# Scores and values in two row tiles of 64, keys written zero-padded from PSUM, weights staged in eight pieces

### What is the reference?

```python
def _L0_gnn_ref(x, Wqkv, bqkv, Wproj, bproj, adj):     # _L1_gnn_ref is the same
    b, n, e = x.shape                                   # 128, 64, 512
    h, dh = (H, e // H)                                 # 16, 32
    qkv = (x @ Wqkv + bqkv).reshape(b, n, 3, h, dh)
    qkv = jnp.transpose(qkv, (2, 0, 3, 1, 4))
    q, k, v = (qkv[0], qkv[1], qkv[2])
    mask = adj + jnp.eye(n, dtype=adj.dtype) > 0
    scale = 1.0 / jnp.sqrt(jnp.asarray(dh, dtype=x.dtype))
    scores = jnp.einsum('bhnd,bhmd->bhnm', q, k) * scale
    scores = jnp.where(mask[None, None], scores, jnp.finfo(scores.dtype).min)
    attn = jax.nn.softmax(scores, axis=-1)
    y = jnp.einsum('bhnm,bhmd->bhnd', attn, v)
    y = jnp.transpose(y, (0, 2, 1, 3)).reshape(b, n, e)
    return y @ Wproj + bproj
x = _layernorm(x + _L0_gnn_ref(x, L0..., adj), axis=-1)
x = _layernorm(x + _L1_gnn_ref(x, L1..., adj), axis=-1)
```

### What was edited?

Each score matmul contracts over 64 partitions (two heads) with 128 moving columns, in two row tiles, 64 a slot where there were 32; each attention-output matmul contracts over the 64 nodes of one graph, with 64 moving columns, again 64 a slot. ACT writes `k_x` directly from PSUM, in two passes for each key tile (one for each head of a row tile, with a scale of 0 or 1 by partition), and `k_t` and `build_kx` go. `p_t` is one transpose over 128 partitions. `ps_y` takes two PSUM banks, and the transposes of x share one bank with the projection (`ps_zt`), with a wait on the previous slot's residual addition. The early `keep_v` and `keep_next_xl` in every fourth slot go; they stand in the slot that they belong to. Weights are staged in eight pieces of 512 KB through three buffers of `[128, 4, 256]`, in place of one buffer of `[128, 4, 1024]`. The diff, cut to its core:

```diff
+RT = 2
+ROWS = P // RT
+HL = HG // RT
+STAGES = 3
+PIECES = 8
+K0, K1, Q0, Q1, V0, V1, P0, P1 = range(PIECES)
...
-        w_stage = sb("w_stage", [P, KT, 2 * E])
+        w_stage = [sb(f"w_stage{b}", [P, KT, E // 2]) for b in range(STAGES)]
...
-        k_t = [sb(f"k_t{b}", [P, KT, TOK]) for b in range(2)]
-        k_x = sb("k_x", [P, KT, HG, P])
+        k_x = [sb(f"k_x{b}", [P, KT, HL, TOK]) for b in range(2)]
+        half = sb("half", [P, HL])
+        b_kx = sb("b_kx", [P, LAYERS, HL, KT])
...
-        p_t = sb("p_t", [P, H, 2, NODES])
+        p_t = sb("p_t", [P, H, NODES])
...
-        ps_t = pb("ps_t", [P, KT * P])
-        ps_y = pb("ps_y", [P, E])
-        ps_z = pb("ps_z", [P, E])
+        ps_zt = pb("ps_zt", [P, E])
+        ps_y = pb("ps_y", [P, 2, E])
...
+        def stage_of(layer, piece):
+
+            n = layer * PIECES + piece
+            return n % STAGES, LOADED * (n // STAGES + 1)
+
+        def place(g, hh):
+
+            return (hh // HL) * (H // RT) + g * HL + hh % HL
...
+            def load_w(layer, piece):
+                at, _ = stage_of(layer, piece)
+                w = weights[layer][2 if piece in (P0, P1) else 0].rearrange("(t p) n -> p t n", p=P)
+                c = (piece % 2) * HALF_E + (E if piece in (K0, K1) else 2 * E if piece in (V0, V1) else 0)
+                sp.dma_start(w_stage[at][:], w[:, :, c:c + HALF_E]).then_inc(w_in[at], LOADED)
...
             def scores(par, p):
+                w = HL * NODES
                 for g in range(KT):
-                    for b in range(2):
-                        for nh in range(HALVES):
-                            r, n0 = Q * (HALVES * b + nh), p * P + b * NODES + nh * Q
-                            last = nc.tensor.matmul(
-                                ps_s[r:r + Q, g * HG * NODES:(g + 1) * HG * NODES].rearrange("p (h m) -> p h m", h=HG),
-                                q_t[par][:, g, n0:n0 + Q], k_x[:, g, :, b * NODES:(b + 1) * NODES],
-                                start=True, stop=True)
+                    for rt in range(RT):
+                        rows, c0 = slice(ROWS * rt, ROWS * rt + ROWS), rt * E + g * w
+                        for b in range(2):
+                            m0 = p * P + b * NODES
+                            for nh in range(HALVES):
+                                r, n0 = Q * (HALVES * b + nh), m0 + nh * Q
+                                last = nc.tensor.matmul(
+                                    ps_s[r:r + Q, c0:c0 + w].rearrange("p (h m) -> p h m", h=HL),
+                                    q_t[par][rows, g, n0:n0 + Q], k_x[par][rows, g, :, m0:m0 + NODES],
+                                    start=True, stop=True)
                 last.then_inc(s_done, 1)
...
+                    pe.wait_ge(z_ready, s.count(0) + Z_CREDIT)
                     transpose_x(s.k % 4)
...
                 for g in range(KT):
-                    for hh in range(HG):
-                        h = HG * g + hh
-                        last = nc.tensor.matmul(ps_y[DH * hh:DH * hh + DH, g * P:(g + 1) * P],
-                                                v_s[s.k % 2][:, DH * h:DH * h + DH],
-                                                p_t[:, h, :, :].rearrange("p b n -> p (b n)"),
-                                                start=True, stop=True)
+                    for b in range(2):
+                        rows = slice(NODES * b, NODES * b + NODES)
+                        for hh in range(HG):
+                            h = HG * g + hh
+                            last = nc.tensor.matmul(ps_y[DH * hh:DH * hh + DH, b, g * NODES:(g + 1) * NODES],
+                                                    v_s[s.k % 2][rows, DH * h:DH * h + DH],
+                                                    p_t[rows, place(g, hh), :],
+                                                    start=True, stop=True)
                 last.then_inc(pv_done, 1)
...
-                dense(ps_z[:],
+                if s.has(AHEAD) and s.pair(AHEAD)[0] > 0:
+                    pe.wait_ge(xt_kept, s.count(AHEAD + 1))
+                dense(ps_zt[:],
...
-                c = (t + KT) % TILES
-                dst = k_t[par][:, t, :] if t < KT else q_t[par][:, t - KT, :]
-                nc.scalar.activation(dst, ps_qk[t % 2][:], ACT.Identity,
-                                     bias=b_qk[:, layer, c:c + 1]).then_inc(qk_kept, 1)
+                if t < KT:
+                    for hl in range(HL):
+                        last = nc.scalar.activation(k_x[par][:, t, hl, :], ps_qk[t % 2][:], ACT.Identity,
+                                                    scale=half[:, hl:hl + 1], bias=b_kx[:, layer, hl, t:t + 1])
+                else:
+                    last = nc.scalar.activation(q_t[par][:, t - KT, :], ps_qk[t % 2][:], ACT.Identity,
+                                                bias=b_qk[:, layer, t - KT:t - KT + 1])
+                last.then_inc(qk_kept, 1)
...
-            def build_kx(par, p):
-
-                for hh in range(HG):
-                    rows = slice(DH * hh, DH * hh + DH)
-                    last = nc.scalar.copy(k_x[rows, :, hh, :], k_t[par][rows, :, p * P:(p + 1) * P])
-                last.then_inc(kx_built, 1)
...
-                nc.scalar.copy(y_h[:], ps_y[:]).then_inc(yh_kept, 1)
-                if s.has(3):
-                    act.wait_ge(s_done, s.count(3))
-                    if s.p == GROUP - 3:
-                        act.wait_ge(qk_kept, s.tiles(KT - 1))
-                    build_kx(((s.k + 3) // GROUP) % 2, (s.k + 3) % GROUP)
+                nc.scalar.copy(by_graph(y_h), y_of(ps_y)).then_inc(yh_kept, 1)
...
             def transpose_p(b):
-                for g in range(2):
-                    rows = slice(NODES * g, NODES * g + NODES)
-                    last = nc.vector.transpose(p_t[rows, :, g, :],
-                                               e_s[b][rows, :].rearrange("p (h c) -> p h c", h=H))
-                last.then_inc(pt_ready, 1)
+                nc.vector.transpose(p_t[:], e_s[b][:].rearrange("p (h c) -> p h c", h=H)).then_inc(pt_ready, 1)
...
-                if not v_early(s, 0):
+                if not v_ahead(s, 0):
...
-                if s.has(AHEAD) and s.p != GROUP - 1:
-                    keep_next_xl(s, 0)
+                if s.has(AHEAD):
+                    keep_next_xl(s)
...
-                if s.has(1) and v_early(s, 1) and not v_ahead(s, 1):
-                    keep_v(s, 1)
-                if s.p == GROUP - 2 and s.has(AHEAD + 1):
-                    keep_next_xl(s, 1)
-
...
```

More of the change, by code:

```diff
@@ L137, in gnn_kernel @@
         bias_qk_in = sem("bias_qk_in")
-        wk_in = [sem(f"wk_in{half}") for half in range(2)]
-        wq_in = sem("wq_in")
-        w_rest_in = sem("w_rest_in")
+        w_in = [sem(f"w_in{b}") for b in range(STAGES)]
         x_loaded = [sem(f"x_loaded{b}") for b in range(4)]
@@ L143, in gnn_kernel @@
         stored = [sem(f"stored{b}") for b in range(2)]
-        zeroed = sem("zeroed")
+        half_set = sem("half_set")
+        kx_bias = sem("kx_bias")
         mask_step = sem("mask_step")
@@ L181, in gnn_kernel, with piece_of @@
         POOL_STEPS = 3
-        W_HIGHS = 5
-        Q_COLS = slice(0, E)
-        K_HALVES = [slice(E, E + E // 2), slice(E + E // 2, 2 * E)]
+        HALF_E = E // 2
+        def piece_of(piece, qk, v, proj):
+            c = (piece % 2) * HALF_E
+            if piece in (K0, K1):
+                return qk[:, :, E + c:E + c + HALF_E]
+            return (qk if piece in (Q0, Q1) else v if piece in (V0, V1) else proj)[:, :, c:c + HALF_E]
+        def stage_of(layer, piece):
[3 more added lines that the diff above has]
+            return (hh // HL) * (H // RT) + g * HL + hh % HL
         class Slot:
@@ L259, in load_x @@
                 sp.dma_start(x_in[b][:], t_sources[layer][bass.ds(row, P), :]).then_inc(x_loaded[b], LOADED)
[L261 to L274, removed]
+            def load_w(layer, piece):
[3 more added lines that the diff above has]
+                sp.dma_start(w_stage[at][:], w[:, :, c:c + HALF_E]).then_inc(w_in[at], LOADED)
             sp.sem_inc(stored[0], LOADED)
             sp.sem_inc(stored[1], LOADED)
-            load_w_k(0, 0)
+            load_w(0, K0)
             for m in range(4):
                 load_x(0, m * P, m)
-            load_w_k(0, 1)
-            load_w_q(0)
+            load_w(0, K1)
+            load_w(0, Q0)
             with nc.allow_non_contiguous_dma(reason="biases by partition, once"):
@@ L286, in _ @@
                     sp.dma_start(b_qk[:, layer, :], b).then_inc(bias_qk_in, LOADED)
+            sp.wait_ge(wk_low, 1)
+            load_w(0, Q1)
             for m in range(4, 8):
@@ L289, in _ @@
                 load_x(0, m * P, m % 4)
+            sp.wait_ge(wk_low, 2)
+            load_w(0, V0)
             sp.dma_start(eye_s[:], eye).then_inc(const_in, LOADED)
@@ L298, in _ @@
             sp.dma_start(idn[:], ident).then_inc(ident_in, LOADED)
```

(167 more changed lines are left out.)

47 lines of the change are left out of this document (20 added, 27 removed).

### Where does the old version spend its time?

The page is one execution under the profiler, slowest core; times in us unless marked ns, Lnnn a source line. Parts: engine busy times, 40 slices in busy tenths (PEclk is TensorE's granted clock), DMA queues, the critical chain, the costliest instruction groups (busy, mean ns, idle before and its releaser), DMA issues.

```text
span 1929.5 us, 39467 instructions
## 1 busy us (share of the span) xinstructions
PE 1862.1 (97%) x14592; PEld 1421.1 (74%) x14592; DVE 1612.7 (84%) x2314; ACT 1289.6 (67%) x2059; POOL 672.8 (35%) x779
## 2 busy tenths in 40 slices
PE   7899999999999999999999999999999999999996
PEld 5677777777777777777767777777777777777774
DVE  4888888888888898887888888888788878888887
ACT  6676666666667676667767667666666666676663
POOL 1333333433333433334443333333333333333334
PEclk9999999999999999999999999999999999999998
DMA  5111111111211111112211111111121111111111
GB/s 183 34 50 56 61 50 50 66 51 50 67 50 50 67 50 50 61 56 93 94 50 50 57 60 50 56 61 50 50 66 51 50 50 57 59 50 60 40 34 45
DMA packets 63835, 112.66 MB, mean 58 GB/s; under 512 B 8768, under 2 KB 10944, under 8 KB 63680
## 3 DMA queue, kind: packets, MB, share of 16 engines
q1 hardware_dynamic: 63680, 110.27, 17.3%
HBM read 76.69 MB, written 33.55 MB: 57 GB/s over the span
## 4 chain that ended last, share of the span: by engine, by line
PE 89%; DVE 5%; ACT 3%; issue 2%; POOL 0%; DMA 0%; POOLq 0%; DVEq 0%; SPq 0%
PE ps_qk L348 13%; PE ps_qk L349 12%; PE ps_qk L350 12%; PE ps_s L375 10%; PE ps_z L348 6%; PE ps_z L350 6%; PE ps_z L349 6%; PE ps_v L348 6%; PE ps_v L349 6%; PE ps_v L350 6%; PE ps_y L454 5%; ACT e_s L505 2%; PE ps_t L355 1%; DVE xt_l L652 1%; DVE y_l L724 1%
## 5 line engine op out<-in xcount | busy, mean ns | idle before, releaser
L505 ACT ACTIVATE e_s<-t_s 32x512 f32<-32x512 f32 x1024 | 644.6, 629 | 279.3 <-DVE t_s L634 268.5
L348 PE MATMUL ps_qk<-xt_h,wqk_l 128*128 128x512 f32 x1024 | 416.6, 407 | 21.5 <-issue 11.8
L349 PE MATMUL ps_qk<-xt_l,wqk_h 128*128 128x512 f32 x1024 | 406.6, 397 | 0.0
L350 PE MATMUL ps_qk<-xt_h,wqk_h 128*128 128x512 f32 x1024 | 406.1, 397 | 0.0
L798 POOL TENSOR_SCALAR var_eps<-mean_var 128x1 f32<-128x1 f32 x128 | 29.6, 231 | 951.9 <-DVE mean_var L747 951.9
L493 ACT COPY k_x<-k_t 32x512 f32<-32x512 f32 x512 | 316.1, 617 | 41.1 <-PE ps_s L375 35.8
L755 POOL TENSOR_TENSOR e_s<-e_s,row_inv 128x1024 f32<-128x1024 f32 x128 | 246.4, 1925 | 217.8 <-DVE row_inv L641 217.8
L646 DVE STREAM_TRANSPOSE p_t<-e_s 64x1024 f32<-64x1024 f32 x256 | 316.4, 1236 | 4.5 <-POOL e_s L755 2.7
L348 PEld LDWEIGHTS ps_qk<-xt_h,wqk_l 128*128 128x128 f32 x1024 | 193.2, 189 | 88.5 <-issue 36.2
L375 PE MATMUL ps_s<-k_x,q_t 128*32 128x256 f32 x4096 | 247.1, 382 | 0.8 <-ACT q_t L482 0.8
L348 PE MATMUL ps_z<-wp_h,y_l 128*128 128x512 f32 x512 | 209.7, 409 | 29.4 <-DVE y_l L724 27.2
(11 more groups left out here) (50 smaller groups left out, 2570.2 us busy)
## 6 DMA issues: line engine op xcount, KB each, us to landing
x_in<-x_t SPq DMA_DIRECT2D x64, 256.0 KB, 2.8
x_res<-x SPq DMA_DIRECT2D x64, 256.0 KB, 2.9
hidden<-z_out SPq DMA_DIRECT2D x64, 256.0 KB, 2.1
x_in<-hidden SPq DMA_DIRECT2D x64, 256.0 KB, 2.7
x_res<-hidden SPq DMA_DIRECT2D x64, 256.0 KB, 2.7
out<-z_out SPq DMA_DIRECT2D x64, 256.0 KB, 2.1
w_stage<-wqkv SPq DMA_DIRECT2D x4, 1024.0 KB, 7.0
w_stage<-wqkv SPq DMA_DIRECT2D x4, 512.0 KB, 4.5
```

The costliest lines, as they stand in the source:

```text
L348: nc.tensor.matmul(ps, lhs_l(t), rhs_h(t), start=(t == 0), stop=False)
L349: nc.tensor.matmul(ps, lhs_h(t), rhs_l(t), start=False, stop=False)
L350: last = nc.tensor.matmul(ps, lhs_h(t), rhs_h(t), start=False, stop=(t == KT - 1))
L505: last = nc.scalar.activation(e[r_m:r_m + Q, :, nh, :], t[r_n:r_n + Q, :, mh, :], ACT.Exp, scale=SCALE)
```

### How long did it take before?

| what | before |
|---|---|
| median of 3 runs | 1934.13 us (1933.04 to 1934.14) |
| span of the profiled execution | 1929.5 us |
| PE busy | 1862.1 us (97%), 14592 matmuls |
| PEld busy | 1421.1 us (74%) |
| DVE busy | 1612.7 us (84%) |
| ACT busy | 1289.6 us (67%) |
| POOL busy | 672.8 us (35%) |
| granted TensorE clock, mean | 0.993 |
| chain of work that ended last | PE 89%, DVE 5%, ACT 3%, issue 2% |

### What was expected?

TensorE was taken to bound the kernel: 128 us saved on scores and attention output, less about 24 us of projection wait and 16 us for later values and x, gave 88 us, so 1846 us, range 1800 to 1925 us.

### Faster or slower?

The edit cost 0.6% of the run time.

The changed kernel takes 1945.74 us in the median (1942.20 to 1947.19), beside 1934.14 us for the kernel before. The ratio is 1.006, with a 95% interval from 1.0045 to 1.0074: slower by 0.6%. That is within the 2% that parts faster and slower from the same here: neither the faster outcome, to which the prediction gave 0.80, nor the slower one came, but the same, to which it gave 0.03.

A forecast was written before the change was run, and what follows sets the result against it.

The forecast's parts named there:

- The gain of the row tiles: Scores and attention output on PE: two row tiles at work together save 1.0 us a slot, 128 us over 128 slots.
- round of 0.11 us: Score matmuls: eight rounds at the attention output's pace of about 0.11 us make the scores about 0.95 us.
- streamed columns and not issue set the pace: Score matmuls before the change: streaming 256 columns sets the pace; the fifth matmul starts 0.23 us after the first.
- The rival of row tiles that do not run at once: Sixteen rounds leave scores at 1.75 us, attention output 0.8 us a slot longer: about 2035 us; chance of slower 0.17.
- The cost of the later split: Every fourth slot: later values and low part of x, and transposes sharing the projection's bank, cost some 0.5 us, 16 us.
- The projection's wait behind shorter scores: Every fourth slot: shorter scores cover less of the projection's wait for y_l, 27 us before; about 24 us given back.
- Lighter ACT and DVE: Key copies and half the transposes go: about 1.8 us on ACT, 1.2 us on DVE a slot, only loosening the chain.
- The predicted 1.8 us a slot on ACT: ACT's key copies: 2.5 us less two further passes of 0.69 us a slot, an estimate.
- Staging the weights: Staging of the weights: claimed neutral within 3 us.

### Why was the prediction wrong?

The main cause of the measured outcome is the move of the fourth slot's split of x behind the exponentials. With the high part of x alone put back between the two halves of the exponential, the changed kernel took 1870.26 us, 75.5 us less than 1945.74 us and 3.25% under the kernel before. Without that move the change gains 62.4 us; the move cost all of this and some more.

- **The gain of the row tiles.** Predicted: scores from 1.75 to 0.95 us a slot and the attention output from 1.0 to 0.8 us, 128 us in all. Measured: 0.97 and 0.78 us, about 125 us. This step was right, though its round of 0.11 us is 0.125 us by its own source (1.0 us over eight rounds), and eight of those make 1.0 us. Its reading that streamed columns and not issue set the pace holds for the scores: eight of their matmuls start within some 0.05 us, and half the columns took little more than half the time. The rival of row tiles that do not run at once did not come.
- **The cost of the later split, the step that failed.** The prediction put "values and the low part of x kept later", with the shared bank, at 0.5 us in every fourth slot, 16 us. It counted steps of DVE only and left out that ACT's high part of x moves too: this part now stands behind eight exponentials of 5.11 us together, and the next group's first query/key tile needs it. PE waited there 70.6 us in all, 9.3 us at the start and some 2 us in the mean in 30 groups after it (2.73 us at most), and a lower clock came with the waits: 75.5 us in place of 16. Of the term's other parts, the wait for the values' copy was 5.4 us (5.5 before), and PE was not idle ahead of the transposes that share the projection's bank. In the kernel before, the late split and the late copy of the values together cost 35.1 us, and PE's wait for the values' copy grew by 19.0 us in it. Beside the row tiles the split costs more, since PE comes to the tile sooner: 2.17 us after the start of the fourth slot's scores in place of 3.95 us, in one group of each.
- **The clock, a term that the prediction did not have.** In one such group the granted clock after the wait was 0.51 for 6.29 us, and dense matmuls took 0.42 us in place of 0.23 us; in the next it fell behind the projection's wait instead. With nine matmuls more in each wait for the split, which did no useful work, the kernel took 1913.63 us, 32.1 us less, at a mean clock of 0.986 in place of 0.965. Of the 77.0 us of span that the early split gave back, 48.7 us were idle time and 28.3 us a shorter busy time of the same matmuls.
- **The projection's wait behind shorter scores.** The projection needs the low part of y, `y_l`; with shorter scores ahead of it, its wait for that was predicted to grow by 24 us and grew by 25.0 us (27.2 to 52.2 us). The size was right. With `y_l` made ahead of the low part of x in every third slot of four of the first layer, 14.8 us came back once the split was early, and 1.1 us while it was late.
- **Lighter ACT and DVE.** They were to "only loosen" the chain. Their busy time fell by 218 and 230 us, and the time did not fall; what this saving is worth by itself was not tried. The predicted 1.8 us a slot on ACT counts one further pass of 0.69 us a slot, which is what the change adds, and not the two that its words name; measured, ACT lost 1.7 us a slot.
- **Staging the weights.** Predicted neutral within 3 us. The first residual addition comes at 75.80 us where it came at 70.16 us, so the start as a whole is 5.6 us longer; what of it is the staging was not tried.

With the early split back, the kernel is 62.4 us below the kernel before of the same runs (1932.66 us), not 125 us. The profiles of the two hold the difference: PE idles 42.5 us more (109.9 against 67.4), 36.7 us of it before the projection (66.1 against 29.4), and its busy time fell by 103.6 us and not by 125 us, at a mean clock of 0.986 against 0.993. The staging and the start were not taken apart.

### What carries over to other kernels?

When a change shortens the engine that sets the time, recompute for each wait of that engine when the *other* engines deliver: less work on it means that it comes to them sooner. An early step in one slot of a group, which looks like an oddity to tidy up, may be what keeps a 5 us run of exponentials off the path; follow its order on every engine that it passes through. And where the rows show a lower clock behind an idle stretch of TensorE, price the slower matmuls with it: here they were 28.3 of 77.0 us.

### What did the runs show of the hardware?

- Row tiles of 64 x 32 with a weight load for each matmul keep a pace of 15 ns a score matmul (0.97 us over 64) and 12 ns an attention-output matmul (0.78 us over 64). The Trainium skill, "TensorE: Matmul & The Clock Gate", section "Back-to-back issue gap", has about 25 ns as the issue floor of a matmul of up to 64 columns. If that held across tiles, 128 matmuls a slot would take at least 3.2 us, an estimate from that page, where the kernel before took 2.73 us, and the change could not have gained; the measured 1.75 us decides: across eight tiles it does not hold.
- The second halving paid little: from 128 to 64 columns and from four to eight tiles, the attention output went from 0.98 to 0.78 us, the scores, from 256 to 128 columns, from 1.75 to 0.97 us.
- Idle time and clock do not go in proportion. In the changed kernel a wait of 2.73 us (529.71 us) was followed by a granted clock of 0.51 over 6.29 us; two waits of the second layer, of 2.11 us (1136.04 us) and 2.10 us (1195.14 us), were followed by a mean of 0.76 and of 1.00 over the next 7 us. A wait of 1.61 us for `y_l` was followed by a fall in the changed kernel (341.20 us) and by none with the early split (382.12 us). The kernel before with the split late, whose waits for it were some 0.7 us each, kept 0.992 in the mean.
